# A second steady order for five engines in the attention, and maxima by chunk in the feed-forward part

## The chip, the cores and the metric

The kernel runs on one NeuronCore of one Trainium2 chip, in one launch. Five engines work side by side: TensorE (PE, with its weight loads as PEld), VectorE (DVE), ScalarE (ACT), GpSimd (POOL) and SyncE (SP), whose queue issues most DMAs. Each executes its own list in order and waits for the others on semaphores. The metric is device microseconds of one execution; before the change the median of 3 runs is 1310.24 us (1309.41 to 1313.18).

## The reference

Input `x` is 32 batches of 100 rows of 512, the context is 32 batches of 361 rows of 256. With f32 throughout:

```
q  = ln_heads(layernorm(x) @ Wq + bq)                  # 16 heads of 32
k  = ln_heads(y[:, :345] @ Wk + bk);  v = y[:, :345] @ Wv + bv
kd = ln_heads(y[:, 345:] @ Wkd + bkd); vd = y[:, 345:] @ Wvd + bvd
ctx = softmax(q kT / sqrt(32)) v + softmax(q kdT / sqrt(32)) vd
x1 = x + ctx @ Wo + bo
h  = silu(bitlinear(layernorm(x1), w1)) * bitlinear(layernorm(x1), w2)
out = x1 + bitlinear(h, w3)      # bitlinear: rms norm, rows to 8 bits by their
                                 # largest magnitude, weights to -1, 0, 1
```

## The kernel before, in words

Weights and rows of x and y are split into a high and a low part, and a product is three matmuls (L642). First comes a set-up: each weight matrix is centred on DVE (`centre`, L1378 to L1380), its high part made on ACT (`high_w`, L1061), its low part on DVE (`low_w`, L1395). Wq also has its column mean taken out (`flatten`, L1390). Keys and values of the 16 extra rows of all batches ("dca") are made at once and go through DRAM.

Then a loop over 32 batches b, each with 4 groups g of 4 heads. Keys come in 3 chunks of rows: projected on PE (`project_k`), bias on DVE (`bias_k`, L1478), squares on ACT, variance on DVE, power -1/2 on POOL (`k_norm`, L504), scaled on DVE (`norm_k`), turned on PE (`turn_k`, L726), weight and bias on ACT (`affine_k`, L1125), split on DVE and POOL (`high_k`, `low_k`). Queries come in 26 tiles of 125 rows of x, four to five batches, the same way (`turn_x` L691, `project_q`, `turn_q`). `scores` (L769) fills four PSUM banks with a group's scores, DVE takes row maxima (L1518), ACT exponentials (`softmax`, L1143), PE turns them in three chunks (`turn_p`, L779), ACT copies these (`copy_pt`, L1157), and `context` (L794) multiplies with V. `project_o` and `add_x` finish a tile of x1.

The order is written by hand: each engine has a function `body(b)`, a list of steps for batches b-2 to b+3, called for three warm-up batches, then for all, with batches 5 to 24 as a loop of ten bodies run twice. On PE, A and B are two PSUM banks that projections and turns share; `freed(...)` waits for the last reader of a bank. In batches 1, 2 and the last three, ACT also handles pieces of the feed-forward weights (`weight_pieces`).

The feed-forward part is a loop over 25 tiles of 128 rows (`tbody`). On PE a step is: gate and up products of three column chunks of 512, 512 and 384 (`ups`, L960), the next tile turned (`turn_t`, L943), the tile before turned (`turn_h`, L973) and multiplied by w3 (`down`, L984). ACT applies silu per chunk (`swish`, L1329), DVE forms the product z (`hidden`, L1773), and then each row of z needs its sum of squares (`square_z` on ACT, L1310) and its largest magnitude (`z_max` on DVE, L1780), from which `means` (DVE, L1726), `roots` (POOL, L603) and `factors` (DVE, L1732 to L1737) make the scale with which `round_z` (ACT, L1317) rounds it.

Of the kernel before, what the change touches and what calls it, by code (L numbers as in the profile page):

```python
# [60 lines left out]
def build(nc, x, yT, ydT, wq, wk, wv, wkd, wvd, wo, bq, bk, bv, bkd, bvd, bo,  # L61
# [5 lines left out]
    with ExitStack() as ctx:  # L67
# [13 lines left out]
        def pair(name, shape, stack):  # L81
# [97 lines left out]
        fs = sb("fs", [P, 4, 2, 14])  # L179

# [19 lines left out]
        dk_done, dk_biased, dk_squared, dk_sum, dk_var, dk_log, dk_rstd, dk_normed = (  # L200
            sem("dk_" + n) for n in ("done", "biased", "squared", "sum", "var", "log", "rstd", "normed"))
# [33 lines left out]
        z_squared, z_largest, h_turned, h_ready, y_done, out_ready = (  # L235
            sem(n) for n in ("z_squared", "z_largest", "h_turned", "h_ready",
# [149 lines left out]
        def _(sp):  # L386
# [98 lines left out]
        def _(pool):  # L485
# [68 lines left out]
            def body(b):  # L554
                prev2, prev, next1, next2, next3 = (shift(b, k) for k in (-2, -1, 1, 2, 3))
                if live(b):
                    low_k(b, 2)
                if live(next1):
                    k_norm(next1, 1)
                if live(prev2):  # L560
                    low_ctx(prev2)
                if query(b):
                    low_q(tile(b))
                if query(next1):
                    x_norm(tile(next1))
# [5 lines left out]
                if live(next2):  # L571
                    low_y(next2)
                if live(next1):
                    low_k(next1, 0)
                if query(next1):
# [8 lines left out]
                if query(prev):  # L584
                    residual(tile(prev))
# [48 lines left out]
        def _(pe):  # L634
# [190 lines left out]
            def body(b):  # L825
                prev2, prev, next1, next2, next3 = (shift(b, k) for k in (-2, -1, 1, 2, 3))
                A, B = (PJ[b[1] % 2], PJ[1 - b[1] % 2])
                if output(prev2):
                    freed((live(next1), k_biased, CH * num(next1) + 3), (live(b), v_copied, CH * num(b) + 2), (live(prev2), ctx_normed, num(prev2) + 1), (live(b), v_copied, CH * num(b) + 1), (query(next1), xt_low, tile_num(tile(next1)) + 1), (live(next1), k_biased, CH * num(next1) + 1), (query(b), q_biased, tile_num(tile(b)) + 1), (live(prev), v_copied, CH * num(prev) + 3), (live(b), kt_full, CH * num(b) + 1), (query(prev), qt_full, tile_num(tile(prev)) + 1), (live(prev), kt_full, CH * num(prev) + 3), (live(b), k_biased, CH * num(b) + 2), (live(shift(b, -3)), d_copied, num(shift(b, -3)) + 1))
                    project_o(prev2, out_tile(prev2), A)  # L830
# [4 lines left out]
                if query(next1):  # L835
                    freed((live(b), v_copied, CH * num(b) + 3), (live(next1), kt_full, CH * num(next1) + 1))
                    project_q(tile(next1), B)
                if live(prev):
                    context(prev, 1)
                    turn_p(prev, 3, 0)  # L840
                if live(next1):
                    freed((output(prev2), x1_ready, tile_num(out_tile(prev2)) + 1), (live(next1), k_biased, CH * num(next1) + 3))
                    turn_k(next1, 1, A)
                if live(prev):
                    context(prev, 2)
                    turn_p(prev, 3, 1)
                if live(next2):
                    freed((query(next1), q_biased, tile_num(tile(next1)) + 1), (live(b), v_copied, CH * num(b) + 3), (live(next1), kt_full, CH * num(next1) + 1))
# [1033 lines left out]
```

## Time and profile before

| | us |
|---|---|
| median of 3 runs | 1310.24 |
| profiled execution | 1306.65 |
| its span, first to last instruction | 1304.8 |
| busy: PE / PEld / DVE / ACT / POOL | 1165.5 / 836.4 / 972.7 / 932.7 / 737.6 |

The profile is of one execution, and durations below are its. PE is busy 89% of the span; the slices of the page show it near full from about 210 to 900 us and again in the feed-forward part, and with holes in the first 110 us and between the two parts. An engine's idle time matters only where the chain to the end runs through it; DMA is busy under a third of the time outside the start.

### The profile page before, as it was taken

To read this page: it belongs to the slowest core of one execution; us is meant where nothing else is said; L and a number is where in the kernel's file an instruction comes from. 1 tells how busy PE (TensorE), PEld (TensorE's weight loads), DVE (VectorE), ACT (ScalarE), POOL (GpSimd) and SP (SyncE) were. 2 spreads that over 40 slices of the span, in tenths; PEclk is the share of its full clock that TensorE was granted. 3 is DMA by queue.
4 is the path that set the end of the run, shared out by engine and by line. 5 is a ranking of instruction groups with operands and counts; after the bars stand their busy time and mean duration, and the time that the engine had idled before them with its cause. 6 is when DMAs were issued, how large, how long until landed. Compare 5 with 4: busy or idle time off the path is not lost.

```text
span 1304.8 us, 30302 instructions
## 1 busy us (share of the span) xinstructions
PE 1165.5 (89%) x10276; PEld 836.4 (64%) x10276; DVE 972.7 (75%) x1929; ACT 932.7 (71%) x2246; POOL 737.6 (57%) x518
## 2 busy tenths in 40 slices
PE   5538888999999999999999999999877659999997
PEld 2326666777777777777777777777655425555554
DVE  5727756888988897789888888888764257777774
ACT  1326878777877777778777887788888447777775
POOL 2337655778777786678777877777731022222221
PEclk8769979999999999999999999999987579999999
DMA  6022343111111111111121111211133011111110
GB/s 208 32 85 75 84 140 95 38 34 32 38 32 32 40 33 37 34 31 26 36 49 33 24 32 33 51 24 24 45 94 106 23 53 61 54 57 56 50 55 33
DMA packets 76270, 69.29 MB, mean 53 GB/s; under 512 B 47704, under 2 KB 55896, under 8 KB 76120
## 3 DMA queue, kind: packets, MB, share of 16 engines
q1 hardware_dynamic: 71608, 49.02, 13.8%
q10 hardware_dynamic: 4512, 18.36, 4.5%
q8 instruction: 84, 1.38, 0.5%
q14 instruction: 66, 0.54, 0.1%
HBM read 51.09 MB, written 16.25 MB: 52 GB/s over the span
## 4 chain that ended last, share of the span: by engine, by line
PE 64%; ACT 15%; issue 7%; DVE 6%; POOL 5%; DMA 2%; ACTq 1%; SPq 0%; DVEq 0%; POOLq 0%
PE PJ L642 27%; PE PT L779 9%; PE Z L769 5%; PE CTX L794 5%; ACT Pb L1143 3%; PE Z L960 3%; ACT ZQ L1317 3%; ACT Zsq L1310 3%; PE CTX L812 2%; PE PJ L726 2%; PE PJ L984 2%; PE PT L973 2%; POOL kr L504 2%; ACT PTs L1157 1%; ACT Tsq L1299 1%
## 5 line engine op out<-in xcount | busy, mean ns | idle before, releaser
L504 POOL TENSOR_TENSOR kr<-kvar,half 128x16 f32<-128x16 f32 (+1 forms) x96 | 314.0, 3271 | 81.8 <-DVE kvar L1485 74.3
L1143 ACT ACTIVATE Pb<-Z,nmax 100x345 f32<-100x345 f32 x512 | 277.7, 556 | 20.6 <-DVE SD L1513 15.8
L1518 DVE TENSOR_REDUCE nmax<-Z 100x2 f32<-100x690 f32 x256 | 220.0, 869 | 42.4 <-PE Z L769 42.4
L1157 ACT ACTIVATE PTs<-PT 128x400 f32<-128x400 f32 (+1 forms) x384 | 193.7, 504 | 75.8 <-PE PT L779 72.3
L779 PE MATMUL PT<-ident,Pb 100*128 100x100 f32 (+1 forms) x1536 | 211.0, 261 | 33.1 <-ACT PTs L1157 32.5
L779 PEld LDWEIGHTS PT<-ident,Pb 100*128 100x128 f32 (+1 forms) x1536 | 168.0, 151 | 87.0 <-issue 52.0
L960 PE MATMUL Z<-W,XQT 128*128 128x512 fp8e4 (+1 forms) x600 | 128.7, 365 | 1.6 <-issue 0.8
L1143 ACT ACTIVATION_READ_ACCUMULATOR Pb<-Z,nmax 100x1 f32 x512 | 109.2, 213 | 0.0
L504 POOL TENSOR_TENSOR qr<-qvar,half 125x16 f32<-125x16 f32 x26 | 78.5, 3018 | 46.6 <-DVE qvar L1467 46.6
L501 POOL TENSOR_TENSOR KT0low<-KF,KT0high 128x512 fp32r<-128x512 f32 (+1 forms) x48 | 57.9, 1206 | 71.0 <-DVE KT0high L1500 71.0
L960 PEld LDWEIGHTS Z<-W,XQT 128*128 128x128 bf16 x600 | 58.9, 98 | 60.5 <-issue 4.9
L794 PE MATMUL CTX<-PTs,V 128*32 128x100 f32 (+1 forms) x3072 | 96.8, 261 | 0.3 <-ACT PTs L1157 0.3
L501 POOL TENSOR_TENSOR KT1low<-KF,KT1high 128x512 fp32r<-128x512 f32 (+1 forms) x48 | 58.8, 1225 | 62.9 <-DVE KT1high L1500 62.9
L794 PEld LDWEIGHTS CTX<-PTs,V 128*32 128x32 f32 (+1 forms) x3072 | 67.3, 113 | 24.6 <-issue 18.8
L603 POOL TENSOR_TENSOR fs<-fs,ones_half 128x2 f32<-128x2 f32 (+1 forms) x27 | 18.4, 680 | 111.5 <-DVE fs L1726 111.5
L1773 DVE SCALAR_TENSOR_TENSOR WS<-Z,fs,SG 128x512 f32<-128x512 f32 (+1 forms) x75 | 52.8, 704 | 35.3 <-ACT SG L1329 30.4
L1478 DVE TENSOR_TENSOR Kb<-PJ,Bk 128x512 f32<-128x512 f32 (+1 forms) x96 | 65.6, 684 | 17.9 <-PE PJ L642 8.2
L504 POOL TENSOR_TENSOR fs<-fs,half 128x1 f32<-128x1 f32 (+1 forms) x52 | 32.0, 615 | 78.4 <-DVE fs L1749 78.4
L1125 ACT ACTIVATE KF<-PJ,norm 128x512 f32<-128x512 f32 (+1 forms) x96 | 71.9, 749 | 0.9 <-ACT RW L1039 0.9
L1483 DVE TENSOR_REDUCE kvar<-Ksq 128x16 f32<-128x512 f32 (+1 forms) x96 | 65.0, 677 | 5.7 <-ACT Ksq L1112 5.6
L984 PE MATMUL PJ<-W,HQT 128*128 128x512 fp8e4 x275 | 68.7, 384 | 0.3 <-ACT HQT L1338 0.3
L1112 ACT ACTIVATE Ksq<-Kb 128x512 f32<-128x512 f32 (+1 forms) x96 | 60.0, 625 | 11.4 <-DVE Kb L1478 10.9
(216 smaller groups left out, 2988.0 us busy)
## 6 DMA issues: line engine op xcount, KB each, us to landing
Yf<-yT SPq DMA_DIRECT2D x32, 361.0 KB, 3.5
XC<-x_scratch SPq DMA_DIRECT2D x25, 256.0 KB, 2.8
out<-OUT SPq DMA_DIRECT2D x25, 256.0 KB, 2.0
Xb<-x SPq DMA_DIRECT2D x25, 250.0 KB
x_scratch<-X SPq DMA_DIRECT2D x25, 250.0 KB
RW<-w1r ACTq DMA_DIRECT2D x8, 704.0 KB, 4.2
RW<-w2r ACTq DMA_DIRECT2D x8, 704.0 KB, 4.1
RW<-w3r ACTq DMA_DIRECT2D x8, 704.0 KB, 4.1
```

What stands on the lines that cost most here:

```text
L501: pool.tensor_tensor(dst, full, high.bitcast(F32), ALU.subtract).then_inc(ready, 1)
L504: pool.tensor_tensor(dst, src, half[0:rows, 0:n], ALU.pow).then_inc(ready, 1)
L642: mm = pe.matmul(out_, l, r, start=n == 0, stop=n == len(terms) - 1)
L779: mm = pe.transpose(PT[0:ROWS[c], j * S1:j * S1 + S1], Pb[0:S1, g % 2, j, c * P:c * P + ROWS[c]], ident[0:S1, 0:S1])
L794: mm = pe.matmul(CTX[HD * j:HD * j + HD, g * S1:g * S1 + S1], V[b[1] % 2][0:K, c, HD * h:HD * h + HD], PTs[CH * (g % 2) + c][0:K, j * S1:j ...
L960: mm = pe.matmul(bank_[:, 0:NCOL[n]], XQT[t[1] % 2][:, c * P:c * P + P], W12[w][:, c * HID + NOFF[n]:c * HID + NOFF[n] + NCOL[n]], start=c ...
L984: mm = pe.matmul(YB[:, :], HQT[:, k * P:k * P + P], W3[:, k * QD:k * QD + QD], start=k == 0, stop=k == HC - 1)
L1125: act.activation(KF[(b[1] + c) % 2][:, :, 0:R], src, ACT.Identity, bias=KB_, scale=KW).then_inc(kt_full, 1)
L1143: act.activation(Pb[0:S1, g % 2, j, :], S[j][0:S1, 0:MAIN], ACT.Exp, bias=nmax[:, h:h + 1], accum_out=rsum[b[1] % 2][:, h:h + 1]).then_inc ...
L1157: act.activation(PTs[CH * (g % 2) + c][0:ROWS[c], :], PT[0:ROWS[c], 0:GROUP * S1], ACT.Copy).then_inc(pt_copied, 1)
L1478: dve.tensor_tensor(Kb[c][0:R, :], bk_[0:R, :], Bk[0:R, :], ALU.add).then_inc(k_biased, 1)
L1518: dve.tensor_reduce(nmax[:, h:h + 2], Z[0:S1, 2 * i:2 * i + 2, 0:MAIN], X, ALU.max, negate=True).then_inc(s_max, 1)
```

## The change

It rearranges `body(b)` on PE, DVE, ACT and POOL, and with it which bank (A or B) a step uses and what `freed` waits for. In the set-up it moves the load of the second tile of x and of the third batch of y forward in SP's queue, the bias Bk among the loads that ACT issues first, and the preparation of Wq forward on DVE; the semaphore dk_log is folded into dk_rstd. In the feed-forward loop the maximum and the sum of squares of z are taken per column chunk, and each gets a last small reduction over three values.

```diff
             load_w(wof, wo, wo_loaded)
+            load_x((0, 1))
             load_y((0, 1))
 
             sp.wait_ge(dv_copied, DT)
             sp.dma_start(vd_dram.rearrange("(t p) n -> p t n", p=P), VD[:, :, :]).then_inc(d_stored, 16)
+            load_y((0, 2))
...
             load_dca((0, 0))
-            load_x((0, 1))
-            load_y((0, 2))
             sp.wait_ge(o_ready, 1)
...
+            load_bias(Bk, bk, norm_loaded)
             act.wait_ge(wk_loaded, 16)
-            for dst, src in ((Bk, bk), (Bq, bq), (Bo, bo)):
+            for dst, src in ((Bq, bq), (Bo, bo)):
...
-            def square_z(t):
+            def square_z(t, n):
                 k = t[1] % 4
-                act.wait_ge(z_done, 3 * tnum(t) + 3)
-                act.activation(Zsq, WS[:, k % 2, :], ACT.Square, scale=HID ** -0.5, accum_out=z_factor(t, SQUARES)).then_inc(z_squared, 1)
+                act.wait_ge(z_done, 3 * tnum(t) + n + 1)
+                r = slice(NOFF[n], NOFF[n] + NCOL[n])
+                act.activation(Zsq[:, r], WS[:, k % 2, r], ACT.Square, scale=HID ** -0.5, accum_out=zsum[:, k % 2, n:n + 1]).then_inc(z_squared, 1)
...
+            def z_max_all(t):
+                T, k = tnum(t), t[1] % 2
+                dve.wait_ge(z_largest, 4 * T + 3)
+                dve.tensor_reduce(z_factor(t, LARGEST), zmax[:, k, :], X, ALU.max).then_inc(z_largest, 1)
...
+                    z = shift(e, -2)
+                    dve.wait_ge(z_squared, 3 * tnum(z) + 3)
+                    dve.tensor_reduce(z_factor(z, SQUARES), zsum[:, z[1] % 2, :], X, ALU.add).then_inc(z_summed, 1)
+                    dve.wait_ge(z_summed, tnum(z) + 1)
```

The first place is the start of SP's queue. Before, from the load of Wo on (Xb is a tile of x, Yf a batch of y, vd, kd and VB the extra values and keys):

```order
L388 DMA wof<-wo 128x4x512
L402 DMA Yf<-yT 128x2x361
L433 DMA vd_scratch<-VD 128x4x512
L436 DMA kd_scratch<-KDThigh 128x4x512
L436 DMA kd_scratch<-KDTlow 128x4x512
L415 DMA VB<-vd_scratch 16x2x32 x8
L398 DMA Xb<-x 125x512
```

The same stretch of SP's queue now:

```order
L389 DMA wof<-wo 128x4x512
L399 DMA Xb<-x 125x512
L403 DMA Yf<-yT 128x2x361
L435 DMA vd_scratch<-VD 128x4x512
L403 DMA Yf<-yT 128x2x361
L439 DMA kd_scratch<-KDThigh 128x4x512
L439 DMA kd_scratch<-KDTlow 128x4x512
L416 DMA VB<-vd_scratch 16x2x32 x8
```

The second tile of x stood behind the stores of the extra keys and values and now stands ahead of them; the third batch of y moved between them.

The second place is Wq's preparation on DVE in the set-up. Before (the extra keys are DK, their scale dr, their variance dvar):

```order
L1390 SCALAR_TENSOR_TENSOR wqf<-PT,wqf 128x2048
L1432 BN_STATS xstat<-Xb 125x6
L1478 TENSOR_TENSOR Kb<-PJ,Bk 89x512
L1411 TENSOR_TENSOR cmean<-dr 128x64
L1412 TENSOR_TENSOR cmean<-cmean,dvar 128x64
L1413 TENSOR_SCALAR cmean<-cmean 128x64
L1414 TENSOR_TENSOR dr<-dr,cmean 128x64
L1418 TENSOR_TENSOR DK<-Z,dr 128x512 x2
L1378 TENSOR_REDUCE cmean<-wqf 128x64
L1379 TENSOR_SCALAR cmean<-cmean 128x64
L1380 TENSOR_TENSOR wqf<-wqf,cmean 128x2048
```

The same work on DVE now:

```order
L1389 SCALAR_TENSOR_TENSOR wqf<-PT,wqf 128x2048
L1377 TENSOR_REDUCE cmean<-wqf 128x64
L1378 TENSOR_SCALAR cmean<-cmean 128x64
L1379 TENSOR_TENSOR wqf<-wqf,cmean 128x2048
L1477 TENSOR_TENSOR Kb<-PJ,Bk 89x512
L1394 TENSOR_TENSOR Wqlow<-wqf,Wqhigh 128x2048
L1402 TENSOR_REDUCE dvar<-VD 128x16
L1404 TENSOR_SCALAR dvar<-dvar 128x16
L1482 TENSOR_REDUCE kvar<-Ksq 89x16
L1484 TENSOR_SCALAR kvar<-kvar 89x16
L1410 TENSOR_TENSOR cmean<-dr 128x64
```

Both halves of Wq's preparation and its low part now come before the last variance and the scale of the extra keys; the low part came 14 rows further down before.

The third place is one step of the feed-forward loop on ACT, from one first silu chunk (SG) to the last square. Before:

```order
L1329 ACTIVATE SG<-Z,fs 128x512
L1317 ACTIVATE ZQ<-WS,fs 128x1408
L1329 ACTIVATE SG<-Z,fs 128x512
L1305 ACTIVATE XQT<-PJ 128x512
L1338 ACTIVATE HQT<-PT 128x512
L1338 ACTIVATE HQT<-CTX 128x512
L1329 ACTIVATE SG<-Z,fs 128x384
L1338 ACTIVATE HQT<-PT 128x384
L1299 ACTIVATE Tsq,fs<-TN 128x512
L1310 ACTIVATE Zsq,fs<-WS 128x1408
```

The same step on ACT now:

```order
L1326 ACTIVATE SG<-Z,fs 128x512
L1314 ACTIVATE ZQ<-WS,fs 128x1408
L1326 ACTIVATE SG<-Z,fs 128x512
L1301 ACTIVATE XQT<-PJ 128x512
L1335 ACTIVATE HQT<-PT 128x512
L1335 ACTIVATE HQT<-CTX 128x512
L1307 ACTIVATE Zsq,zsum<-WS 128x512
L1326 ACTIVATE SG<-Z,fs 128x384
L1307 ACTIVATE Zsq,zsum<-WS 128x512
L1335 ACTIVATE HQT<-PT 128x384
L1295 ACTIVATE Tsq,fs<-TN 128x512
L1307 ACTIVATE Zsq,zsum<-WS 128x384
```

One square over 1408 columns at the end became three, one ahead of the third silu chunk, one behind it, one at the end.

## Rows read from the trace of the kernel before

**Rows 1.** Stages: from:to, length; busy us (instructions) by engine; granted clock, DMA share, GB/s.

```profile
0.00:109.30 109.30, 52.39 (x158) 31.51 (x159) 59.40 (x89) 30.24 (x44) 34.84 (x33) 0.80 0.30 99
109.30:211.50 102.20, 85.60 (x732) 64.28 (x732) 65.38 (x131) 78.65 (x194) 66.78 (x35) 0.88 0.38 112
211.50:894.60 683.10, 675.87 (x6993) 524.73 (x6992) 576.22 (x1160) 533.52 (x1460) 520.12 (x286) 1.00 0.15 35
...
1057.90:1283.40 225.50, 215.70 (x1177) 117.63 (x1178) 173.22 (x354) 168.21 (x284) 55.50 (x119) 0.99 0.15 50
```

**Rows 2.** PE in order of time, set-up: start, us, what [idle before <-releaser].

```profile
62.29 0.76 PE L642 MATMUL PJ<-Wqhigh,XNThigh 128*125 128x512 f32 x1 [12.60 <-DVE Wqlow L1395]
...
91.41 1.06 PE L691 MATMUL PJ<-ident,Xb 125*128 125x125 f32 x4 [21.17 <-DMA Xb<-x]
...
109.30 0.63 PE L769 MATMUL Z<-KT0high,QThigh 32*100 32x362 f32 x4 [3.07 <-issue]
```

**Rows 3.** SP's queue in order of time, the second tile of x.

```profile
86.39 0.49 SPq L398 DMA_DIRECT2D Xb<-x  x1
```

**Rows 4.** DVE in order of time, set-up.

```profile
20.49 0.69 DVE L1378 TENSOR_REDUCE cmean<-Bk 128x16 f32<-128x512 f32 x1 [4.13 <-DMA bvT<-bvd]
...
35.61 2.29 DVE L1390 SCALAR_TENSOR_TENSOR wqf<-PT,wqf 128x2048 f32<-128x2048 f32 x1 [0.16 <-PE PT L684]
...
59.86 2.28 DVE L1395 TENSOR_TENSOR Wqlow<-wqf,Wqhigh 128x2048 fp32r<-128x2048 f32 x1
```

**Rows 5.** ACT in order of time, set-up.

```profile
49.34 1.90 ACT L1061 ACTIVATE Wqhigh<-wqf 128x2048 fp32r<-128x2048 f32 x1
...
52.61 0.76 ACT L1087 ACTIVATE Yd<-Z,norm 128x512 f32<-128x512 f32 x1
```

**Rows 6.** POOL in order of time, set-up.

```profile
53.70 2.91 POOL L504 TENSOR_TENSOR kr<-kvar,half 89x16 f32<-89x16 f32 x1 [5.05 <-DVE kvar L1485]
56.58 2.48 POOL L501 TENSOR_TENSOR KDTlow<-Yd,KDThigh 128x512 fp32r<-128x512 f32 x2
62.67 1.73 POOL L501 TENSOR_TENSOR Y1low<-Yf,Y1high 128x722 fp32r<-128x722 f32 x1 [3.61 <-DVE Y1high L1445]
```

**Rows 7.** PE, feed-forward: the turn of z in two steps that follow.

```profile
1156.24 0.66 PE L973 MATMUL PT<-ident,ZQ 128*128 128x128 f32 x4 [0.32 <-ACT ZQ L1317]
...
1165.64 0.66 PE L973 MATMUL PT<-ident,ZQ 128*128 128x128 f32 x4 [0.32 <-ACT ZQ L1317]
```

**Rows 8.** ACT, the same step.

```profile
1156.09 0.67 ACT L1329 ACTIVATE SG<-Z,fs 128x512 f32<-128x512 f32 x1
...
1160.24 0.62 ACT L1299 ACTIVATE Tsq<-TN 128x512 f32<-128x512 f32 x1
...
1160.86 1.37 ACT L1310 ACTIVATE Zsq<-WS 128x1408 f32<-128x1408 f32 x1
...
1164.12 1.47 ACT L1317 ACTIVATE ZQ<-WS,fs 128x1408 f32<-128x1408 f32 x1 [1.12 <-DVE fs L1737]
```

**Rows 9.** DVE, the same step.

```profile
1158.79 0.62 DVE L1773 SCALAR_TENSOR_TENSOR WS<-Z,fs,SG 128x384 f32<-128x384 f32 x1 [0.87 <-ACT SG L1329]
...
1159.78 1.61 DVE L1780 TENSOR_REDUCE fs<-WS 128x1 f32<-128x1408 f32 x1
1161.31 0.68 DVE L1758 TENSOR_REDUCE fs<-TN 128x1 f32<-128x512 f32 x1
1162.42 0.17 DVE L1726 TENSOR_SCALAR fs<-fs 128x2 f32<-128x2 f32 x1 [0.43 <-ACT Zsq L1310]
```

**Rows 10.** ACT in the attention's steady part, around one second group of scores.

```profile
681.80 0.63 ACT L1106 ACTIVATE QF<-Qb 125x512 f32<-125x512 f32 x1 [2.29 <-DVE Qb L1459]
...
684.16 0.56 ACT L1143 ACTIVATE Pb<-Z,nmax 100x345 f32<-100x345 f32 x1
684.68 0.80 ACT L1125 ACTIVATE KF<-PJ,norm 128x512 f32<-128x512 f32 x1
```

**Rows 11.** PE at the same place, the second group of scores.

```profile
685.41 0.42 PE L769 MATMUL Z<-KT0high,QThigh 32*100 32x362 f32 x4
```

More of the change, by code:

```diff
@@ L199, in build @@
             sem(n) for n in ("f_abs", "f_sum", "f_step", "f_rounded", "f_clipped", "f_quant"))
-        dk_done, dk_biased, dk_squared, dk_sum, dk_var, dk_log, dk_rstd, dk_normed = (
-            sem("dk_" + n) for n in ("done", "biased", "squared", "sum", "var", "log", "rstd", "normed"))
+        dk_done, dk_biased, dk_squared, dk_sum, dk_var, dk_rstd, dk_normed = (
+            sem("dk_" + n) for n in ("done", "biased", "squared", "sum", "var", "rstd", "normed"))
         dkt_done, dkt_high, dkt_low, dv_done, dv_copied, d_stored = (
@@ L583, in body @@
                     k_norm(next2, 0)
-                if query(prev):
-                    residual(tile(prev))
+                if live(next1):
+                    low_k(next1, 2)
             for k in (-3, -2, -1):
@@ L856, in body @@
                     turn_d(prev, A)
+                    context(prev, 2)
+                if query(next2):
+                    freed((live(next2), k_biased, CH * num(next2) + 2))
+                    turn_x(tile(next2), B)
+                    if at(b, -2):
+                        sum_wq()
+                if live(prev):
+                    context(prev, 3)
                 if live(b):
                     turn_p(b, 0, 0)
-                if query(next2):
-                    freed((live(next2), k_biased, CH * num(next2) + 1))
-                    turn_x(tile(next2), B)
@@ L892, in body @@
                 if live(b):
+                    scores(b, 2)
+                    turn_p(b, 1, 0)
                     context(b, 0)
                 if query(next1):
+                    freed((live(next1), v_copied, CH * num(next1) + 1))
+                    turn_q(tile(next1), B)
+                if live(next1):
                     freed((live(next1), kt_full, CH * num(next1) + 3))
-                    turn_q(tile(next1), A)
+                    project_v(next1, 1, A)
                 if live(b):
@@ L898, in body @@
                     turn_p(b, 1, 1)
-                if live(next1):
-                    freed((live(prev), ctx_normed, num(prev) + 1), (live(next1), v_copied, CH * num(next1) + 1))
-                    project_v(next1, 1, B)
+                if live(next2):
+                    freed((query(next1), qt_full, tile_num(tile(next1)) + 1), (live(next1), v_copied, CH * num(next1) + 1), (query(next2), xt_low, tile_num(tile(next2)) + 1), (live(next2), k_biased, CH * num(next2) + 2))
+                    project_k(next2, 2, B)
+                    if at(b, -2):
+                        for t in (1, 2, 3):
+                            project_dca_v(t)
+                        for t in range(DT):
+                            turn_dca(t)
@@ L902, in body @@
                 if live(b):
                     turn_p(b, 1, 2)
+                    scores(b, 3)
                 if live(next2):
-                    freed((query(next1), qt_full, tile_num(tile(next1)) + 1), (live(next1), kt_full, CH * num(next1) + 3), (live(next2), k_biased, CH * num(next2) + 2))
+                    freed((live(next1), v_copied, CH * num(next1) + 2), (live(next2), k_biased, CH * num(next2) + 1))
                     turn_k(next2, 0, A)
-                if live(b):
-                    scores(b, 3)
-                    turn_p(b, 2, 0)
@@ L910, in body @@
-                if live(next2):
-                    freed((live(next1), v_copied, CH * num(next1) + 2), (query(next2), xt_low, tile_num(tile(next2)) + 1), (live(next2), k_biased, CH * num(next2) + 1))
-                    project_k(next2, 2, B)
-                    if at(b, -2):
-                        turn_dca(0)
-                        turn_dca(1)
-                        for t in (1, 2, 3):
-                            project_dca_v(t)
-                        turn_dca(2)
-                        turn_dca(3)
@@ L1634, in body @@
                         var_dca(0)
+                if query(next1):
+                    var_q(tile(next1))
+                if live(next2):
+                    bias_k(next2, 1, B)
+                    if at(b, -2):
+                        bias_dca(2)
+                        bias_dca(3)
                 if live(b):
```

301 lines of the change are left out of this document (146 added, 155 removed).

## The prediction

> **What bounds the kernel now.** I first cut the span into stages and read the busy time of each engine in them [rows 1]. Up to the first scores, at 109.30 us, PE is busy for only 52.4 us and no other engine for more than 59.4, so this stretch is made of waits. In the steady attention (211.50 to 894.60) PE is busy for 675.9 of 683.1 us; whatever happens on the other engines there, the order can win at most the 7.2 us in which PE is idle, unless it makes PE's own list shorter. In the 24 steps of the feed-forward loop (225.5 us, so 9.40 a step) PE is busy for 215.7, ACT for 168.2 and DVE for 173.2. So I went on to PE's rows in order of time at the start and in one feed-forward step, and looked for what ended each idle time.
>
> At the start two holes stand out [rows 2]. PE is idle for 12.60 us before the first projection of queries at 62.29, and DVE's low part of Wq (Wqlow) ends that. It is idle for 21.17 us before the turn of the second tile of x at 91.41, and the DMA of that tile ends it: SP issued it only at 86.39 [rows 3], since it stood in SP's queue behind the stores of the extra keys and values and behind what is read back from them. In a feed-forward step PE is idle for 0.32 us before it turns the rounded z, in both steps shown [rows 7], and ACT's ZQ ends that.
>
> **The change at the start.** *The load of the second tile of x.* It now stands behind the load of Wo, ahead of anything that SP waits for, so the 21.17 us go. Had only this been done, PE would have turned the tile at 91.41 - 21.17 = 70.24. The load itself is small (125 rows of 512) and its neighbours have waits of their own; the third batch of y also moves forward past the two key stores, which nothing on the path waits for: I cost both at 0.
>
> *Wq's preparation.* Before, flattening ended at 35.61 + 2.29 = 37.90 [rows 4]. Centring is a reduction and a subtraction over 2048 columns, each of about the 2.28 us that Wqlow took, with a small step between: some 4.8. ACT's high part takes 1.90 [rows 5] and the low part 2.28. Back to back this ends by 37.90 + 4.8 + 1.90 + 2.28 = 46.9, against 59.86 + 2.28 = 62.14 before; and some 2.5 us earlier still if DVE doesn't wait 4.13 us for biases [rows 4], since Bk, which the first keys need, is now among ACT's first loads. So Wq no longer ends the hole. What is late next is the extra keys: their variance and scale on DVE stand behind Wqlow now, and on PE their turns stand ahead of the projection of queries. Before, the first of them was scaled by ACT at 52.61 [rows 5]. With Wqlow in front of them I count 45.3 for the variance of the last, 47.2 for logarithm and exponential on ACT, 50.9 for scale and two of the norms, 54.0 for the rest, and 1.5 for turns on PE: the projection starts at about 55.5, 6.8 us sooner and not 12.6.
>
> *From there to the turn of the second tile.* The whole of the two holes would give 70.24 - 12.60 = 57.6; POOL doesn't allow that. It has to do the low part of the second batch of y (1.73), a power for the keys (2.91) and two low parts of the extra keys (2.48 for the pair) [rows 6], one behind the other, 7.1 us and 0.7 for a small step between; after them come two more scalings of extra keys on ACT and a projection of keys on PE that needs the bank. Placed from 54.5 on, POOL is through at 62.3, ACT with the scaling of the keys at 64.7, PE's projection at the lower clock at 67.7, and the turn comes at 68.4. That is 23.0 us sooner. The bounds are 21.2 (the second hole alone) and 33.8 (both whole); POOL's rows put it near the lower.
>
> *From the turn to the first scores.* It took 109.30 - 91.41 = 17.9 us, 3.07 of them an idle time of PE for which the trace shows no releaser [rows 2]. Four turns of 125 columns took 1.06 us at 91.41, after the long idle time, against 0.66 for four of 128 in the feed-forward loop [rows 7]; the mean granted clock of the set-up is 0.80 [rows 1]. Without the hole PE's clock is less often at its lower level, and the rest of the work (two chunks of values, turned queries) is spread otherwise: I place 13.3 us, which is 4 us less, between 0 and 7. Together: 23 + 4 = **27 us**, bounds 20 and 31.
>
> The early Bk moves 256 KB among the first weights. The set-up moved 99 GB/s on average at a DMA share of 0.30 [rows 1], which makes 330 GB/s at full share, an estimate; at that rate the load costs 0.8 us if everything behind it shifts: 0 to +0.8, and I take 0, since the first needed weight is ready well before its use. The Trainium skill says that a load issued by another engine doesn't get a queue of its own, but interleaves on the same 16 DMA engines (DMA: Bandwidth & Descriptors, "Issuing engines are not separate DMA queues"). By it the 0.8 would be paid by the weights that are in flight; no row here has that load at that place.
>
> **The change in the steady attention.** The same groups of matmuls stand in another order, with the banks swapped to suit. PE is at 99% [rows 1], so there is hardly a gain. Where it could lose is the second group of scores, whose banks are freed by four exponentials. Before, ACT waited 2.29 us for the biased queries (681.80), and the last of the four ended at 684.16 + 0.56 = 684.72 [rows 10], 0.69 us ahead of the scores at 685.41 [rows 11]. Now a scaling of keys (0.80, a slot of some 0.67 in the queue) stands ahead of three of them, where one copy less stands there (0.39), so they end 0.28 later; PE arrives 0.29 later too, as its list up to there is longer by so much. The slack stays between 0.3 and 0.7 us. I take 0, and 4 us either way.
>
> **The change in the feed-forward loop.** One square over 1408 columns takes 1.37 on ACT [rows 8]; 512 columns of TN took 0.62, so I take 0.62 + 0.62 + 0.50 = 1.74 for three: ACT pays 0.3 us more a step, and stays under 80% busy. The maximum over 1408 takes 1.61 on DVE [rows 9]; a row of 512 took 0.68 there, with the next behind it some 0.6 later. The path of one step before ran: last product (1158.79), maximum, then TN's, then `means` at 1162.42, which had waited 0.43 for the square [rows 9], then ZQ at 1164.12, whose end lets the next silu start at 1156.09 + 9.40 = 1165.49. In the new order only the last chunk of z is left: `means` to ZQ 1.70, ZQ 1.37, silu to last product 2.70, product 0.62, squares and maximum of the last chunk beside the maximum of TN 0.54 + 0.45 + 0.47 + 0.64, and two small sums over three values 0.4: 8.89. PE's own list is 9.40 - 0.32 = 9.08 [rows 7], so PE is the bound, at about 9.0 to 9.1: 0.3 to 0.5 us a step. I take 0.40, and 24 x 0.40 = **9.6 us** (7 to 12), with 0.9 for the same chain behind the last tile, where PE has nothing else to do.
>
> The rows say that one ACT instruction of 512 columns costs 0.62, and three cost 0.3 more than one of 1408. The Trainium skill says that ScalarE pays about 93 ns for each instruction on SBUF, that larger instructions raise throughput where the engine is saturated, but that breaking them up may let work be completed sooner where it isn't and makes others wait (Perfetto Trace Analysis, "Optimizing Scalar/DVE Operations"). By its figure two more instructions would cost an estimated 0.19 us a step on ACT; by the rows 0.3. Its condition holds in the trace: ACT is busy for 168.2 of 225.5 us [rows 1].
>
> **The sum.** 1306.65 (the profiled execution) - 27 - 9.6 - 0.9 = 1269.1. The median of the runs shown, 1310.24, is 1.0027 of that execution, so about **1272** is forecast, with 1262 to 1281 as its own range (20 to 31 at the start, 7 to 13 in the feed-forward part, 4 either way in the steady part).
>
> **Rivals.** *The hole at the start only moves.* Once x is there, POOL or the extra keys end PE's wait, and 12 us are won instead of 27, because the extra keys' low parts stand behind `k_norm` on POOL and the bank that the turn needs is freed only behind them, later than I placed it. For it speaks that POOL's list is long [rows 6]; against it, that PE without the load would have arrived at 70.24. 1306.65 - 12 - 10.5 = 1284, so 1288. That the tile of x lands late after all, behind the weights that are loaded ahead of it, would end here too.
>
> *The feed-forward step doesn't shorten.* ACT's silu of the third chunk now stands behind a square of 0.62 in its queue, and that square waits for DVE's product; if this makes the last product 0.4 later, nothing is won. For it speaks DVE's wait of 0.87 for just that silu at 1158.79 [rows 9]; against it ACT's idle share. 1306.65 - 27 = 1279.7, so 1283.
>
> *The steady order costs more than all this wins* (the other side). Place: the second group of scores. If the four exponentials come late there, PE waits in every body; the 2.29 us in which ACT waits for the queries [rows 10] are then on PE's path, less a slack of 0.3 to 0.7, in some 26 bodies: 1.6 to 2.0 each, 42 to 52 us, against 37.5 won: 1311 to 1321, so 1315 to 1325. It decides from 37.5 / 26 = 1.44 us a body. For it speaks the small slack; against it, that on PE the other groups of the body leave the same distance.
>
> **How the numbers follow.** Forecast 0.63, first rival 0.14, second 0.13, third 0.07, and 0.03 for an order that wins some us in the steady part as well. Their times are 1272, 1288, 1283, some 1320, and 1265. A range of 1258 to 1290 leaves out the third rival and the outer parts of the others. About 0.3% (4 us) is what a measurement of this kernel can tell from no change: slower 0.07, the same 0.03 (a third rival at a lower price), faster 0.90.
>
> **What would show it.** The first scores at about 82 us and no PE row that the x load ends; the first projection of queries near 55, released by the extra keys. A feed-forward step of 9.0 us in which ZQ ends no idle time on PE. In the steady stage the same PE busy time and under 12 us idle. Wrong would be: first scores after 92, a step of 9.3 or more, or a second group of scores that waits for ACT in every body.

## The result: 0.7% faster, a quarter of the forecast

The changed kernel takes 1301.67 us (median of 6 runs, 1295.48 to 1305.26) against 1310.64 before: a ratio of 0.9926, 95% interval 0.9898 to 0.9954. Forecast were 1272, with 1258 to 1290 as the range. The profiled execution has a span of 1296.9 us, against 1304.8.

The stages of the changed kernel, cut at the same events as in [rows 1]: up to the first scores of the first batch, bodies 0 to 2, the steady part, and 24 steps of the feed-forward loop. Columns as there: from:to, length, busy us (instructions) of PE, PEld, DVE, ACT and POOL, granted clock, DMA share, GB/s.

```profile
0.00:82.90 82.90, 54.28 (x158) 30.13 (x158) 57.83 (x85) 29.68 (x43) 33.55 (x32) 0.86 0.39 130
82.90:190.00 107.10, 86.29 (x731) 66.44 (x731) 72.08 (x134) 80.18 (x194) 65.11 (x35) 0.87 0.36 106
190.00:886.50 696.50, 680.00 (x6997) 526.75 (x6996) 631.77 (x1160) 538.38 (x1461) 533.58 (x286) 0.99 0.15 34
...
1059.00:1275.30 216.30, 213.06 (x1172) 119.10 (x1173) 180.62 (x448) 178.83 (x378) 55.50 (x119) 0.99 0.16 52
```

The first stage is 26.4 us shorter, but the next two are 4.9 and 13.4 us longer, with the same instructions. DVE's busy time in the third rose from 576.2 to 631.8 us for the same 1160 instructions, and the time in which PE stands rose from 7.2 to 16.5 us. From here on I count a body from its first row of scores (L769 into Z) to the next batch's; so measured, the two profiles differ like this:

| part | forecast, us | measured, us |
|---|---|---|
| start, up to the first scores | -27 | -26.4 |
| bodies 0 to 2 (sums of weight magnitudes on ACT in 1 and 2) | 0 | +4.9 (102.2 to 107.1) |
| bodies 3 to 28 | 0, 4 either way | +13.7 (708.7 to 722.4) |
| bodies 29 and 30 (weights rounded on ACT) | 0 | +6.6 (71.9 to 78.5) |
| from there to the first feed-forward product | 0 | +2.3 |
| feed-forward loop and end | -10.5 | -9.1 |

PE in the set-up of the changed kernel: projection of queries, turn of the second tile of x, first scores, against [rows 2].

```profile
55.01 0.78 PE L642 MATMUL PJ<-Wqhigh,XNThigh 128*125 128x512 f32 x1
...
67.82 1.10 PE L691 MATMUL PJ<-ident,Xb 125*128 125x125 f32 x4 [0.79 <-DVE Kb L1477]
...
82.92 0.42 PE L769 MATMUL Z<-KT0high,QThigh 32*100 32x362 f32 x4
```

The three starts were placed at 55.5, 68.4 and about 82. The hole of 21.17 us that the load of x ended is now 0.79, ended by the bias of keys.

One step of the feed-forward loop after, against [rows 7 to 9]: ZQ, PE's turn of z, two of the squares by chunk, the last product, and the turn of z one step later.

```profile
1143.54 1.47 ACT L1314 ACTIVATE ZQ<-WS,fs 128x1408 f32<-128x1408 f32 x1 [0.73 <-DVE fs L1741]
...
1145.06 0.66 PE L972 MATMUL PT<-ident,ZQ 128*128 128x128 f32 x4
...
1146.91 0.65 ACT L1307 ACTIVATE Zsq<-WS 128x512 f32<-128x512 f32 x1
...
1147.99 0.65 ACT L1307 ACTIVATE Zsq<-WS 128x512 f32<-128x512 f32 x1
...
1148.22 0.62 DVE L1777 SCALAR_TENSOR_TENSOR WS<-Z,fs,SG 128x384 f32<-128x384 f32 x1 [0.69 <-ACT SG L1326]
...
1154.07 0.66 PE L972 MATMUL PT<-ident,ZQ 128*128 128x128 f32 x4
```

PE's rows have no idle time before them any more, and a step takes 1154.07 - 1145.06 = 9.01 us. So the two gains that the change was counted on came as worked out; the attention took some 27 us back.

### The profile page after: what moved, and what is told of

It is laid out like the page before. It is cut to its first block, busy times and chain, and to the rows that moved or that the text cites. A ratio compares the mean times of both kernels' runs of the same rounds, so it can differ in the third digit from the quotient of the medians.

```text
span 1296.9 us, 30507 instructions
## 1 busy us (share of the span) xinstructions
PE 1172.1 (90%) x10276; PEld 843.8 (65%) x10276; DVE 1045.8 (81%) x2029; ACT 950.2 (73%) x2346; POOL 748.6 (58%) x518
## 4 chain that ended last, share of the span: by engine, by line
PE 56%; issue 14%; ACT 12%; DVE 10%; DMA 4%; POOL 3%; ACTq 1%; DVEq 0%; SPq 0%; POOLq 0%
PE PJ L642 25%; PE PT L779 9%; PE CTX L794 5%; PE Z L769 5%; DMA Xb<-x 3%; PE PJ L726 3%; ACT Pb L1143 2%; PE Z L959 2%; DVE nmax L1517 2%; PE CTX L812 2%; ACT Zsq L1307 2%; PE PJ L983 1%; ACT HQT L1335 1%; POOL kr L505 1%; POOL fs L603 1%
## 5 line engine op out<-in xcount | busy, mean ns | idle before, releaser
L779 PEld LDWEIGHTS PT<-ident,Pb 100*128 100x128 f32 (+1 forms) x1536 | 170.6, 152 | 107.4 <-issue 43.9
L1517 DVE TENSOR_REDUCE nmax<-Z 100x2 f32<-100x690 f32 x256 | 217.2, 868 | 21.2 <-PE Z L769 21.2
L505 POOL TENSOR_TENSOR qr<-qvar,half 125x16 f32<-125x16 f32 x26 | 84.8, 3261 | 78.8 <-DVE qvar L1466 78.8
L1489 DVE TENSOR_TENSOR Kb<-Kb,kr 128x512 f32<-128x512 f32 (+1 forms) x96 | 93.5, 974 | 0.3 <-POOL kr L505 0.3
L794 PEld LDWEIGHTS CTX<-PTs,V 128*32 128x32 f32 (+1 forms) x3072 | 69.5, 115 | 21.7 <-issue 13.7
L1125 ACT ACTIVATE KF<-PJ,norm 128x512 f32<-128x512 f32 (+1 forms) x96 | 70.4, 733 | 13.1 <-PE PJ L726 13.1
L548 POOL TENSOR_TENSOR CNlow<-CF,CNhigh 128x400 fp32r<-128x400 f32 (+1 forms) x38 | 40.4, 1070 | 57.4 <-DVE CNhigh L1569 57.4
L502 POOL TENSOR_TENSOR KT1low<-KF,KT1high 128x512 fp32r<-128x512 f32 (+1 forms) x48 | 53.6, 1117 | 33.8 <-DVE KT1high L1499 33.2
```

Source lines behind the costliest of these rows:

```text
L505: pool.tensor_tensor(dst, src, half[0:rows, 0:n], ALU.pow).then_inc(ready, 1)
L779: mm = pe.transpose(PT[0:ROWS[c], j * S1:j * S1 + S1], Pb[0:S1, g % 2, j, c * P:c * P + ROWS[c]], ident[0:S1, 0:S1])
L794: mm = pe.matmul(CTX[HD * j:HD * j + HD, g * S1:g * S1 + S1], V[b[1] % 2][0:K, c, HD * h:HD * h + HD], PTs[CH * (g % 2) + c][0:K, j * S1:j ...
L1125: act.activation(KF[(b[1] + c) % 2][:, :, 0:R], src, ACT.Identity, bias=KB_, scale=KW).then_inc(kt_full, 1)
L1489: dve.tensor_tensor(heads(Kb[c][0:R, :]), heads(Kb[c][0:R, :]), spread(kr[0:R, c, :], HD), ALU.mult).then_inc(k_normed, 1)
L1517: dve.tensor_reduce(nmax[:, h:h + 2], Z[0:S1, 2 * i:2 * i + 2, 0:MAIN], X, ALU.max, negate=True).then_inc(s_max, 1)
```

## The experiments

*Which part wins and which loses?* Three kernels put parts of the change on the kernel before, whose steady order they keep. The first has the feed-forward edits alone (`square_z`, `z_max`, `z_max_all`, the sum in `means`, as in the diff above).

> The kernel before with the chunked maxima and squares of the feed-forward loop alone (set-up and attention order as before). Theory A (each part wins what its own stage shows; the new steady order loses it): the step falls from 9.40 to 9.0 us, 24 steps and the end give 9 us, so about 1301. Theory B (the early start is given back in the attention under any order) says the same here. Should the step depend on the new order, it would stay at 9.4 and the time at 1310.

1301.32 against 1311.09 us, 0.9923 (0.9907 to 0.994): 9.8 us, under the old order too.

The second adds the loads (the second tile of x, the third batch of y and Bk):

```diff
+            load_x((0, 1))
             load_y((0, 1))
...
+            load_y((0, 2))
...
-            load_x((0, 1))
-            load_y((0, 2))
...
+            load_bias(Bk, bk, norm_loaded)
...
-            for dst, src in ((Bk, bk), (Bq, bq), (Bo, bo)):
+            for dst, src in ((Bq, bq), (Bo, bo)):
```

> The kernel before, its steady order kept, with the earlier loads (second tile of x, third batch of y, Bk) and the chunked feed-forward loop; Wq's preparation stays late. Theory A: the 21 us hole goes and nothing gives it back, so 1310.6 - 21 - 9 = 1281 (1277 to 1285), first scores near 87. Theory B: the first scores come 20 us earlier, but bodies 0 to 2 and the last ones get longer as in the changed kernel; 1293 to 1301.

1277.21 us, 0.9737 (0.9721 to 0.9753): 24 us more for the loads alone, and nothing gives it back. Bodies 0 to 2 take 102.2 us, as before the change. Its PE in the set-up:

```profile
68.51 0.65 PE L692 MATMUL PJ<-ident,Xb 125*128 125x125 f32 x4 [2.26 <-DVE Kb L1483]
...
86.69 0.63 PE L770 MATMUL Z<-KT0high,QThigh 32*100 32x362 f32 x4 [3.86 <-POOL QTlow L502]
```

The third also prepares Wq early, in the old order:

```diff
-                        high_w(Wq, wqf, wq_centred, 2, wq_high)
...
+                        high_w(Wq, wqf, wq_centred, 2, wq_high)
...
-                        low_w(Wq, wqf, wq_high, q_ready)
...
-                        var_dca(3)
...
                         flatten(wqf[:, :, :])
+                        centre(wqf[:, :, :], QC, wq_centred, 2)
...
+                        low_w(Wq, wqf, wq_high, q_ready)
+                        var_dca(3)
...
-                        centre(wqf[:, :, :], QC, wq_centred, 2)
```

> As the run before it, and Wq is flattened, centred and split early, as in the changed kernel. Theory A: first scores near 83, another 3 to 6 us, so 1275 to 1279, which is my forecast for the change without its steady order. Theory B: 1293 to 1301, as without Wq.

1278.34 us, 0.9755 (0.9738 to 0.9771): no gain over the second run, and first scores at 88.06, where 83 was expected. With x there in time, preparing Wq early brings nothing in the old order; in the second run POOL's low part of the queries ends the last wait, as the row of 86.69 shows. Theory A stands: the new order is what costs some 24 us. The forecast's own range of 1262 to 1281 holds both runs without that order, though their first scores are 21 to 23 us sooner and not 27.

*The branch back.* In the changed kernel bodies 13 and 14 take 29.7 and 34.4 us where bodies 8 and 9 take 26.1 and 28.1. There the loop of ten bodies branches back, on each engine at its own place. PE of the changed kernel around it, by stretches (columns as above), and below it PE of the kernel before.

```profile
482.00:486.00 4.00, 3.50 (x33) 2.71 (x34) 2.33 (x5) 3.47 (x10) 2.92 (x5) 0.66 0.17 44
...
518.40:521.50 3.10, 0.01 (x1) 0.02 (x1) 2.15 (x4) 0.78 (x1) 2.16 (x2) 0.89 0.03 12
521.50:524.70 3.20, 3.20 (x10) 2.27 (x11) 0.00 (x0) 2.25 (x8) 0.00 (x0) 0.50 0.02 5
524.70:528.00 3.30, 3.30 (x12) 2.66 (x11) 0.78 (x3) 1.36 (x4) 2.30 (x3) 0.56 0.03 7
```

```profile
500.50:501.70 1.20, 0.02 (x1) 0.00 (x0) 0.66 (x2) 1.07 (x4) 1.20 (x1) 1.00 0.08 14
501.70:505.00 3.30, 3.25 (x29) 2.39 (x30) 1.43 (x3) 3.30 (x9) 2.71 (x3) 1.00 0.14 32
...
535.30:537.20 1.90, 0.04 (x2) 0.04 (x1) 0.00 (x0) 1.10 (x4) 0.01 (x1) 1.00 0.26 88
537.20:540.00 2.80, 2.80 (x12) 2.10 (x12) 0.42 (x1) 0.00 (x0) 0.00 (x0) 1.00 0.05 9
```

In the new order PE stands for 3.1 us with nothing to wait for, and then runs for 6.5 us at about half clock (0.50 is the lower of its two levels, 1.2 GHz). Before, it stood for 1.2 and 1.9 us, and the granted clock stayed at 1.00. The idle times of the changed kernel on PE, and the one of ACT that is behind the first:

```profile
482.50 0.56 PE L779 MATMUL PT<-ident,Pb 100*128 100x100 f32 x4 [2.21 <-ACT PTs L1157]
...
521.49 0.92 PE L779 MATMUL PT<-ident,Pb 100*128 100x100 f32 x4 [3.10 <-issue]
```

```profile
481.95 0.50 ACT L1157 ACTIVATE PTs<-PT 89x400 f32<-89x400 f32 x1 [2.36 <-issue]
```

Both orders were run with the twenty bodies written out:

```diff
-            with eng.Fori(0, 2) as i:
-                for k in range(5, 15):
-                    body((i, k))
+            for k in range(5, 25):
+                body((0, k))
```

> The changed kernel with the twenty bodies of batches 5 to 24 written out instead of a loop of ten run twice: no engine branches back in the attention. Theory A1 (the branch costs it 2.2 us at PE's wait for ACT and 3.1 us at PE's own, and some 2 to 3 us of lower clock behind these): bodies 13 and 14 fall from 29.7 and 34.4 to some 28, and the time by 6 to 8 us to about 1294. Rival: the instructions arrive no sooner when written out, and the time stays at 1301.

1287.93 us, 0.9846 (0.9809 to 0.9883): 13.7 us less, about twice what I had counted; the body behind the loop's entry (29.7 us, now 28.2) and body 15 gain too. The four runs lie between 1285.6 and 1296.4, so the 13.7 is loose: the ratios differ by 0.008, which is 10.5 us, and the profiled spans by 13.1.

> The old steady order with the early loads and the chunked feed-forward loop (1277.2), its twenty loop bodies written out. Theory C (the branch back costs the new order more than the old one): here bodies 13 to 15 are only 4.8 us over their twins, so the time falls by 4 to 5 us to about 1272.5. Rival (the branch costs any order the same 13 us): 1264.

1271.64 us, 0.972 (0.9702 to 0.9738): 5.6 us less than with the loop, of which 2.9 are also between the kernel before in the two sets of runs (1311.09 and 1308.23); the two ratios' intervals overlap. In the profiles bodies 13 to 15 and body 5 fall by 12.4 us in the new order and by 5.4 in the old one. In the other kernels of the old order with the loop (before, and the first and third above), bodies 13 to 15 take 4.1 to 7.8 us more than written out. So the branch costs the new order more, by 7 us in this pair of profiles and 8 in the times. The Trainium skill says that a taken branch breaks the sequential prefetch of instructions and can stop the engine for the fetch of its target (Runtime: NRT & Kernel Launch, "Instruction fetch mechanics"). The trace agrees: idle times of 1.2 to 3.1 us on PE there, which are gone when the loop is.

Two kernels keep the loop and the order of the instructions, and let one engine's body begin at another step. PE's first, with project_o last ahead of the branch (the steps up to it moved to the end, for the next batch):

```diff
-                if live(prev):
-                    turn_p(prev, 2, 0)
...
-                    project_o(prev2, out_tile(prev2), B)
...
                     turn_k(next2, 0, A)
+                if live(b):
+                    turn_p(b, 2, 0)
...
+                    project_o(prev, out_tile(prev), A)
```

> The changed kernel with the loop kept, but PE's body begins and ends at another step: project_o now stands last ahead of the branch, 12 matmuls of 512 columns, where a turn of keys (4 of 128) stood; the order of PE's instructions is the same. Theory D (how long PE stands at its own branch depends on how much work is queued ahead of it): PE's 3.1 us of idle time at body 14 shrinks below 1.9, the lower clock behind it goes, and the time falls by 3 to 6 us to 1296 to 1299. Rival (the fetch alone sets the stall, wherever the branch stands): 3.1 us at another place and 1301.

1298.85 us, 0.9921 (0.9902 to 0.994), about the ratio of the changed kernel (0.9926). PE's idle time went along with the branch and was 3.26 us: theory D falls, though the time lies in the range that it gave, and why the idle time is longer than the 1.5 to 1.9 us of the old order stays open. The granted clock behind it stayed at 1.00 here, so a lower clock doesn't follow each idle time of this length. ACT's body then, from `copy_pt(prev2, 2, 2)` on, where ACT waits for PE in every body:

```diff
-                if live(prev2):
-                    copy_pt(prev2, 0, 2)
...
-                    copy_v(prev, 2, B)
                 if live(prev2):
                     copy_pt(prev2, 2, 2)
...
+                if live(prev):
+                    copy_pt(prev, 0, 2)
...
+                    copy_v(b, 2, A)
```

> The changed kernel, loop kept (1301.7), with ACT's body beginning and ending at another step: the branch back stands ahead of the last copy of a group's turned weights, for which ACT waits 1.2 to 1.8 us in every body anyway, instead of ahead of one that PE needs at once. The order of ACT's instructions is the same. Theory I (ACT's 2.4 us at its branch stop PE for 2.2 us, and the lower clock behind that costs some 1.7): PE's wait of 2.2 us in body 13 shrinks below 1.2, the clock there stays up, and the time falls by 3 to 4 us to about 1298. Rival (the stall comes on top of whatever wait stands there): 1301.

1295.18 us, 0.9897 (0.9862 to 0.9933). PE's waits around the branch in this kernel (us in total, times, longest):

```profile
PE PT L779 <- issue: 2.9, 1, 2.9
PE PJ L802 <- DVE Kb L1477: 0.4, 1, 0.4
```

The wait for ACT's copy, 2.2 us in the changed kernel, is gone, and body 13 falls from 29.7 to 25.8 us. Theory I holds for ACT's share, in the profile; as a time it isn't settled, since the intervals of the two ratios overlap.

*Bodies 1 and 2.* The sums over 64 of 1408 columns, the others left out, in both orders written out:

```diff
-                act.activation(RW[m % 2][:, :], RW[m % 2][:, :], ACT.Abs, accum_out=wabs[:, m:m + 1]).then_inc(f_abs, 1)
+                act.activation(RW[m % 2][:, 0:64], RW[m % 2][:, 0:64], ACT.Abs, accum_out=wabs[:, m:m + 1]).then_inc(f_abs, 1)
```

> The changed kernel, written out, with the twelve sums of weight magnitudes on ACT in bodies 1 and 2 taken over 64 of 1408 columns (the other columns are left out). Theory E (what bodies 0 to 2 lose against the old order is where the new order puts these pieces): bodies 1 and 2 fall from 38.5 and 42.8 to some 28 each, the time from 1288 to 1264 to 1268, and the three bodies end within 1.5 us of the old order's without the sums. Rival (the early start itself is given back there, by something else than the sums): the three bodies stay 4 us or more longer than the old order's.

> The same cut of the sums to 64 columns in the old steady order with early loads and chunked feed-forward loop, written out. Bodies 1 and 2 fall from 37.5 and 40.6 to 28 each, and the time by some 20 us to 1250 to 1254; it is the yardstick for the run before it (Theory E: bodies 0 to 2 within 1.5 us of each other in the two; rival: 4 us or more apart).

1263.54 us (0.9671, 0.9649 to 0.9692) and 1252.06 (0.9576, 0.956 to 0.9592). Bodies 1 and 2 of the new order, and of the old one:

```profile
109.00:168.50 59.50, 53.44 (x556) 41.33 (x556) 50.76 (x94) 46.95 (x143) 44.17 (x25) 1.00 0.48 152
```

```profile
111.30:170.80 59.50, 54.20 (x556) 41.57 (x556) 47.24 (x94) 47.12 (x144) 45.21 (x24) 1.00 0.49 155
```

Both take 59.5 us; with the whole sums they take 81.3 and 78.1, at granted clocks of 0.85 and 0.87. So the 3.2 us lost there come with the sums. Body 0 keeps its 1.9 us (26.2 against 24.3), so theory E holds for two of three bodies (the three differ by 1.9 us in all, where it said 1.5).

Body 0 also differs between profiles of the new order. In each of the following PE waits 2.1 us for ACT's copy in that body, ahead of a turn of exponentials (Pb). In the changed kernel and in the kernels of 1287.93 and 1263.54 us the granted clock in the 3.3 us behind the wait was 1.00, and the body took 26.2 us. In the two kernels with a body begun at another step, and in the first of the next part (1276.44 us), it was 0.50 there, and the body took 29.0. So the +4.9 us of bodies 0 to 2 in the table stands for the better case; the latter three profiles have 110.2 us for these bodies, 8.0 more than the kernel before.

*The last bodies.* The roundings over 64 of 1408 columns, the others left unrounded, in both orders:

```diff
-                act.activation(RW[m % 2][:, :], RW[m % 2][:, :], ACT.Copy, bias=MAGIC,
+                act.activation(RW[m % 2][:, 0:64], RW[m % 2][:, 0:64], ACT.Copy, bias=MAGIC,
```

> The changed kernel, written out, with the twelve roundings of weight pieces on ACT in the last three bodies taken over 64 of 1408 columns (the other columns stay unrounded); the twelve instructions that store the pieces stay whole. From the first scores of body 29 to the end of the attention it lost 7.8 us against the old order, written out. Theory F (the pieces, where the new order puts them, do that): with half of their ACT time gone the loss falls below 4 us, and the time by 12 to 16 us to 1272 to 1276. Rival (something else in the tail): it stays at 8 us.

> The same cut of the roundings to 64 columns in the old order with early loads and chunked feed-forward loop, written out (1271.6). It is the yardstick for the run before it: 1258 to 1263, body 29 near 31 and body 30 near 32 us.

1276.44 us (0.9742, 0.972 to 0.9767) and 1258.34 (0.9616, 0.96 to 0.9632). Bodies 29 and 30 of the new order and of the old one:

```profile
903.40:975.00 71.60, 59.70 (x547) 45.68 (x546) 45.68 (x88) 51.85 (x128) 33.45 (x20) 0.86 0.28 81
```

```profile
893.60:957.80 64.20, 56.30 (x551) 42.67 (x550) 43.46 (x85) 51.03 (x128) 34.15 (x20) 0.92 0.31 91
```

The loss does not shrink with the work: 7.4 us here and about 1 behind it, 8.4 in all up to the end, against 7.8 with the whole roundings. Theory F falls. In both pairs PE stands 4 us longer in the new order (11.9 against 7.9 us in the stretches above, 17.4 against 13.2 with the whole roundings); the other 3.4 us of the stretches above are PE's own work, at a granted clock of 0.86 against 0.92. What the waits of body 30 show, in the changed kernel and before, is that ACT too stands there, for PE's turned weights:

```profile
ACT PTs L1157 <- PE PT L779: 4.8, 6, 1.6
```

```profile
ACT PTs L1157 <- PE PT L779: 1.0, 3, 0.4
```

A copy now follows its turn closely, so PE waits for ACT, then ACT for PE. That this makes the loss is read from the trace and was not isolated, so the cause of the loss in the last bodies stays open.

*The first scores of bodies without project_o.* PE's waits in the steady stage (bodies 3 to 27), in the changed kernel and in the one before:

```profile
PE Z L769 <- ACT Pb L1143: 7.0, 5, 1.5
PE PT L779 <- ACT PTs L1157: 3.5, 7, 2.2
PE PT L779 <- issue: 3.1, 1, 3.1
```

```profile
PE PJ L642 <- issue: 1.9, 1, 1.9
PE Z L769 <- ACT Pb L1143: 1.6, 5, 0.5
PE PT L779 <- ACT PTs L1157: 1.2, 1, 1.2
```

The wait of the first scores (Z for ACT's Pb) is 5.4 us longer: five times, at the first scores of the bodies after which no tile is finished. In both written-out kernels it stays (7.5 and 2.6). ACT's order there was changed:

```diff
-                if live(b):
+                late = live(prev2) and not output(shift(b, -3)) and b[1] > 4
+                if live(b) and not late:
                     square_k(b, 2)
...
                     softmax(prev2, 15)
+                if live(b) and late:
+                    square_k(b, 2)
+                    affine_k(b, 0, A)
```

> The changed kernel, written out (1287.9), with one edit on ACT in the bodies whose first scores wait 1.5 us (those without project_o): the last square and the first scaling of keys stand behind the four exponentials that free the scores' banks, not ahead of them. Theory G (ACT's order sets that wait): the four can start only with DVE's row maxima, some 0.7 us sooner than now, so 1.5 falls to 0.8, five times: 3 to 4 us, 1284 to 1285. Rival (DVE, whose instructions got longer beside POOL's, sets it): the wait stays at 1.5 and the time at 1288.

1297.39 us, 0.9919 (0.989 to 0.9947), 9.5 us more than without the edit, which neither theory G nor its rival had. The wait fell from 1.5 to 1.2 us and not to 0.8, and others opened in the bodies behind it (0.6 us for ACT's copies, 1.1 for DVE's queries; 30.1 for 27.6 us). So 0.3 of the wait goes with ACT's order, and this edit shows no more. Then POOL's body alone was put back into the old order:

```diff
-                if live(prev2):
-                    low_ctx(prev2)
+                if live(b):
+                    low_k(b, 2)
...
-                if live(next2):
-                    low_y(next2)
                 if query(next1):
                     x_norm(tile(next1))
```

> The changed kernel, written out (1287.9), with POOL's body in the old order; PE, DVE and ACT keep the new one. Theory H (DVE's longer instructions, stretched by POOL's that now run beside them, make the first scores of bodies without project_o wait): DVE's busy time in the steady part falls from 630 towards 576 us, the wait from 1.5 towards 0.5, and the time by 4 to 6 us to 1282 to 1284. Rival (the stretching is off the path; the wait comes from PE's own order, which left only some 3 us of work between a body's fourth scores and the next first ones): DVE's busy time falls and the wait of 1.5 stays, 1287 to 1289; or POOL's results come later for the new order and it gets slower.

1310.05 us, 1.0006 (0.9996 to 1.0015). DVE's busy time in bodies 3 to 28 fell from 656 to 624 us (594 in the old order, written out), but POOL's low parts now ended PE's waits: 1.6 us at the same scores, and others at project_k and project_o. That is the rival's last clause; whether DVE's stretching costs anything can't be told from it.

What is left is PE's own list. The fourth scores of a batch, the last turn ahead of the next batch's scores, and these scores, after and before:

```profile
580.34 0.41 PE L769 MATMUL Z<-KT0high,QThigh 32*100 32x362 f32 x4
...
583.24 0.51 PE L779 MATMUL PT<-ident,Pb 100*128 100x100 f32 x4
585.13 0.41 PE L769 MATMUL Z<-KT1high,QThigh 32*100 32x362 f32 x4 [1.39 <-ACT Pb L1143]
```

```profile
590.58 0.41 PE L769 MATMUL Z<-KT0high,QThigh 32*100 32x362 f32 x4
...
593.03 0.51 PE L779 MATMUL PT<-ident,Pb 100*128 100x100 f32 x4
...
595.21 0.42 PE L769 MATMUL Z<-KT1high,QThigh 32*100 32x362 f32 x4 [0.28 <-ACT Pb L1143]
```

From scores to free banks (maxima, four exponentials) it takes 4.79 and 4.63 us. PE's work in between is 4.79 - 1.39 = 3.40 us now and was 4.35: the projection of the third chunk of keys (1.44) went ahead of the fourth scores, the turn of the first (0.54) behind them. With project_o (2.9 us) in between nothing shows; without it the wait does. The numbers fit; an edit of PE alone that would show it was not tried, so this cause is argued and not shown.

*A version that beats both.* The old order, the loads, the chunked feed-forward part, no loop, and the sums spread:

```diff
-        SUMS = {1: range(0, 6), 2: range(6, 12)}
-        WEIGHED = (0, 3)
+        SUMS = {1: range(0, 3), 2: range(3, 6), 3: range(6, 9), 4: range(9, 12)}
+        WEIGHED = (0, 6)
...
-            SUMMED = ((0, 1), (2,), (3, 4), (5,))
+            SUMMED = ((0,), (1,), (2,), ())
```

> Old order, early loads, chunked feed-forward loop, written out (1271.6), and the twelve sums of weight magnitudes one at a time, three in each of bodies 1 to 4, instead of six in each of bodies 1 and 2 in ones and pairs; the whole computation. Bodies 1 and 2 cost 22 us over their twins. If single sums fit into ACT's idle time, most of it goes: bodies 1 to 4 at some 31 each, 1259 to 1264. Rival (any sum stops PE for its own 1.9 us, wherever it stands): 1268 to 1272.

1269.03 us, 0.9696 (0.968 to 0.9712), the lowest median with the whole computation. The spreading gives 2.6 us by the medians, but the two intervals overlap (0.9702 to 0.9738 without it), so that gain isn't settled. Its rival was nearer: bodies 1 to 4 take 30.5 to 33.9 us, and PE still waits there for ACT, for up to 1.6 us at a time.

## Why the prediction was wrong, point by point

- The holes at the start: right. Forecast 27 us, measured 26.4, with POOL and the bank as the limit for the turn of x. Its parts differ a little: the turn came 23.6 us sooner (forecast 23.0), the stretch to the first scores fell by 2.8 (forecast 4). That Wq's preparation is worth something by itself was wrong in the old order (the third run: nothing). The loads give most, and the new order some 4 us more (82.9 against 86.7). POOL's part of that order isn't what gives them: with POOL's body put back the first scores still came at 83.3.
- The feed-forward step: right, 0.39 us a step and 9.1 in all; PE's list is the bound, ZQ ends no idle time on PE. ACT pays 0.44 us more a step (168.2 to 178.8 us in 24), where 0.3 was taken.
- The steady attention: wrong, and this is the step that failed. "I take 0, and 4 us either way" was 13.7 us for bodies 3 to 28, and some 27 with the bodies about them. Only one place was worked out, the second scores; in bodies 3 to 28 they wait nowhere. One of the signs of being right failed here: PE stood for 16.5 us in the steady stage, where under 12 were named. The argument against the third rival, that "on PE the other groups of the body leave the same distance", was not worked out, and it is false behind the fourth scores: 3.40 us where 4.35 stood. That rival had the right cause, the order, at the wrong place, and its price of 42 to 52 us was too high.
- Not looked at were the bodies that aren't steady: the branch back (7 to 8 us of the loss), the bodies with the sums (3), and the last bodies (some 8, cause open). An order that fits the plain body says little about them.
- The sum's own range: its terms give 1262 at the lower end, but 1306.65 - 20 - 7 + 4 = 1283.65 at the upper, which is 1287 in the median's terms and not 1281. The stated 1258 to 1290 holds both.

Written out, the two orders differ by 16.3 us: the start -4.1, bodies 0 to 2 +5.4, bodies 3 to 28 +5.6, 29 and 30 +4.8, what follows +2.9, which makes 14.6, the difference of the spans. The branch's 7 to 8 come on top.

## What to carry to other kernels

A steady order has to be held against the places where it isn't steady: first and last bodies, the branch of a loop, bodies with extra work. For each group that waits for a bank, count the work that its engine has between the group which fills the bank and the next that needs it, before and after, and in the body with the least work. And where a change has parts that don't need each other, time them apart: here the loads and the feed-forward edits alone give 34 us, of which the new order takes 24.

## What was not expected of the hardware

Writing out a loop that branches back once gave 5.6 us in one order and 13.7 in the other by the medians, 6.0 and 13.1 by the profiled spans. PE stood for 1.5 to 1.9 us at its own branch in the old order and for 2.9 to 3.3 in the new one, wherever its body began.

DVE's instructions can be stretched by POOL's. The scaling of keys and the conversion of KF in the steady part, changed kernel and before (count, then busy us and mean ns):

```profile
L1489 DVE TENSOR_TENSOR Kb<-Kb,kr 128x512 f32<-128x512 f32 x50 | 50.1, 1002 | 0.0
...
L1499 DVE CAST KT0high<-KF 128x512 fp32r<-128x512 f32 x25 | 23.3, 931 | 3.3 <-issue 3.2
```

```profile
L1490 DVE TENSOR_TENSOR Kb<-Kb,kr 128x512 f32<-128x512 f32 x50 | 34.1, 683 | 0.0
...
L1500 DVE CAST KT0high<-KF 128x512 fp32r<-128x512 f32 x25 | 10.5, 419 | 0.0
```

In one case of the changed kernel the conversion of KF (0.42 us before) began as POOL was at work on Y1low, and ended 0.3 us behind it:

```profile
584.58 1.86 DVE L1499 CAST KT0high<-KF 128x512 fp32r<-128x512 f32 x1
```

```profile
584.43 1.72 POOL L502 TENSOR_TENSOR Y1low<-Yf,Y1high 128x722 fp32r<-128x722 f32 x1 [0.55 <-DVE Y1high L1444]
```

The Trainium skill says that DVE and GpSimd share a pair of ports to SBUF, which one holds for a whole instruction while the other is blocked; on DVE's side it names operations in a two-port mode or with two inputs in SBUF (SBUF — State Buffer, "SBUF: two separate sides"). The trace agrees for this conversion: 1.86 us for 0.42. When POOL's order was put back, 32 of the 62 us went that DVE's busy time in bodies 3 to 28 had risen in the kernels written out. Most of that is the conversion, whose mean fell from 1.0 to 0.6 us; the scaling of keys stayed long (0.98 to 0.88 us, and 0.68 in the old order), and what stretches it was not isolated.
